# The fourth product of a pair moved to the head of the next pair's products

### What does this kernel compute?

```python
Wi_b = Wi[expert_idx]                       # (8, 512, 2048)
Wo_b = Wo[expert_idx]                       # (8, 2048, 512)
h = gelu(einsum('bsh,bhi->bsi', x, Wi_b) + bi_b, approximate=False)
o = einsum('bsi,bih->bsh', h, Wo_b) + bo_b
r = o + x
y = (r - mean(r)) * rsqrt(var(r) + 1e-12) * g_b + be_b
# rotation of neighbouring elements, by theta and phi of the sequence
out = stack([x0*ct + x1*st, -x0*st + x1*ct, x2*cp + x3*sp, -x2*sp + x3*cp])
```

### What was edited?

A pair's fourth product is issued ahead of the next pair's first product, except for the last pair of a batch; the two `add_tile` of a pair then stand together. ScalarE takes the gelu of a pair's second tile, then the seed of the next pair, at the head of the next pair. The direct tiles 0 and 1 of later batches go to banks SIDE and 0 in place of 0 and 1, and the seed of the first pair there no longer waits for the end of tile 1's gelu. In the first batch, tile 2's rows are added before the first pair and no longer inside it. The squares of the former batch's rows are taken after the load of the next weights' high part. VectorE takes the second half of LOWER before the low part of the next weights, and the low part of the second tile's hidden rows in the next pair.

```diff
         def seeded_ahead(b, t):
-            return t == RING + 2 if is_first(b) else t == LAG
+            return not is_first(b) and t == LAG
...
         def sum_bank(b, t):
             if not in_pair(b, t):
-                return t % RING
+                return t % RING if is_first(b) or t >= RING else (SIDE, 0)[t]
             return LOWER if t % 2 else upper(t)
...
                 product(upper(t), weights_in(b, t, 0), x_part(0, 0), onto=False).then_inc(first_summed, 1)
-                if is_first(b) and t == RING:
-                    add_tile(b, t - LAG)
...
                 if is_first(b):
                     first_group()
-                    for t in range(LAG):
+                    for t in range(LAG + 1):
                         add_tile(b, t, first=(t == 0))
...
                 for t in pair_tiles(b):
+                    if t - 2 in pair_tiles(b):
+                        fourth_product(b, t - 2)
                     six_products(b, t)
-                    if is_first(b) and t == RING:
-                        add_tile(b, t - 1)
+                    if not (is_first(b) and t == RING):
+                        add_tile(b, t - LAG, first=(t == LAG))
+                    if t + 2 not in pair_tiles(b):
                         fourth_product(b, t)
-                        continue
-                    add_tile(b, t - LAG, first=(t == LAG))
-                    fourth_product(b, t)
                     add_tile(b, t - 1)
...
             def seed_lower(b, t):
+                if t - 2 in pair_tiles(b):
+                    act.wait_ge(hidden_ready, TILES * b + t)
                 act.wait_ge(first_summed, nth(b, t))
-                if seeded_ahead(b, t):
-                    act.wait_ge(hidden_ready, TILES * b + t)
...
             def pair(b, e, t, former, last):
                 n = nth(b, t)
-                if not seeded_ahead(b, t):
+                if t - 2 in pair_tiles(b):
+                    gelu(b, e, t - 1)
+                    seed_lower(b, t)
+                    high_h(b, t - 1)
+                elif not seeded_ahead(b, t):
                     seed_lower(b, t)
...
-                gelu(b, e, t + 1)
-                if t + 2 in pair_tiles(b) and seeded_ahead(b, t + 2):
-                    seed_lower(b, t + 2)
-                high_h(b, t + 1)
+                if t + 2 not in pair_tiles(b):
+                    activate(b, e, t + 1)
...
+                    if t - 2 in pair_tiles(b):
+                        low_h(b, t - 1)
                     upper_right(b, t)
+                    if not last_pair:
+                        lower_right(b, t)
                     low_w(b, t + (LAG if early else 1))
-                    lower_right(b, t)
+                    if last_pair:
+                        lower_right(b, t)
                     low_h(b, t)
...
-                    low_h(b, t + 1)
+                    if last_pair:
+                        low_h(b, t + 1)
```

More of the change, by code:

```diff
@@ L579, in square_rows @@
             def square_rows(b, s):
+                if s > 0:
+                    act.wait_ge(squares_totalled, SB * b + s)
                 act.activation(squares[:], rows[:, s, :], ACT.Square, bias=minus_mean[:, s:s + 1],
@@ L600, in pair @@
                     high_s(b, t + 2)
[L601 to L605, removed]
                 if not last and t == TILES - LAG:
@@ L609, in pair @@
                     high_ahead(b, t + LAG)
+                if former is not None and t in (LAG, RING):
+                    if t == LAG:
+                        act.wait_ge(mean_ready, b)
+                    square_rows(former, t - LAG)
+                    square_rows(former, t - 1)
                 if not last and t == TILES - RING:
                     scale_tables(b, (cosines,))
-                gelu(b, e, t + 1)
-                if t + 2 in pair_tiles(b) and seeded_ahead(b, t + 2):
-                    seed_lower(b, t + 2)
-                high_h(b, t + 1)
-                if squared:
-                    square_rows(former, t - 1)
+                if t + 2 not in pair_tiles(b):
+                    activate(b, e, t + 1)
             def sines():
@@ L920, in batch @@
                     following = (b, t + 2) if t + 2 in pair_tiles(b) else None if last else (b + 1, LAG)
-                    early = is_first(b) and t == RING
+                    early, last_pair = is_first(b) and t == RING, t + 2 not in pair_tiles(b)
                     if early:
```

### What did one profiled run look like?

How to read it: one execution, slowest core, us unless ns; L and a number is a source line. 1 busy time by engine, 2 the same in 40 slices (tenths; PEclk the granted TensorE clock), 3 DMA queues, 4 the chain that set the end, 5 groups by cost and what they waited for, 6 DMA issues and landing times.

```text
span 692.9 us, 12584 instructions
## 1 busy us (share of the span) xinstructions
PE 684.1 (99%) x4037; PEld 605.6 (87%) x4037; DVE 581.6 (84%) x973; ACT 464.6 (67%) x752; POOL 78.1 (11%) x132
## 2 busy tenths in 40 slices
PE   8999999999999999999999999999999999999996
PEld 5899888998898988989889988889989899899884
DVE  5977598887998879988798888988889888889767
ACT  6765768658676577666776577675677666776661
POOL 0020003200032000320002200112001210013003
PEclk9999999999999999999999999999999999999998
DMA  6856244644447344493434935448453483335701
GB/s 199 270 159 168 92 151 140 192 157 131 149 161 194 125 150 151 136 240 106 140 134 150 243 106 161 133 153 204 136 164 109 162 211 111 106 111 196 196 17 61
DMA packets 40457, 105.24 MB, mean 152 GB/s; under 512 B 4466, under 2 KB 6642, under 8 KB 40434
## 3 DMA queue, kind: packets, MB, share of 16 engines
q1 hardware_dynamic: 35394, 96.03, 42.1%
q0 software_dynamic: 4608, 8.39, 7.1%
q10 hardware_dynamic: 432, 0.53, 0.3%
HBM read 96.54 MB, written 8.39 MB: 151 GB/s over the span
## 4 chain that ended last, share of the span: by engine, by line
PE 98%; DMA 0%; SPq 0%; DVE 0%; ACT 0%; issue 0%; POOLq 0%; POOL 0%; ACTq 0%
PE row_bank L330 17%; PE row_bank L331 17%; PE row_bank L332 17%; PE h_bank L351 13%; PE h_bank L353 13%; PE h_bank L352 13%; PE h_bank L330 3%; PE h_bank L332 3%; PE h_bank L331 3%; PE h_bank L425 0%; DMA w_raw<-weights_dram 0%; SPq L289 0%; PE h_bank L429 0%; DVE result L839 0%; ACT squares L580 0%
## 5 line engine op out<-in xcount | busy, mean ns | idle before, releaser
L330 PE MATMUL row_bank<-w_high,h_high 128*128 128x512 f32 x504 | 197.4, 392 | 0.0
L331 PE MATMUL row_bank<-w_low,h_high 128*128 128x512 f32 x504 | 197.2, 391 | 0.0
L332 PE MATMUL row_bank<-w_high,h_low 128*128 128x512 f32 x504 | 196.1, 389 | 0.0
L740 DVE TENSOR_TENSOR w_low<-w_raw,w_high 128x1024 fp32r<-128x1024 f32 x122 | 135.1, 1108 | 30.0 <-ACT w_high L530 29.5
L530 ACT CAST w_high<-w_raw 128x1024 fp32r<-128x1024 f32 x122 | 116.6, 955 | 18.4 <-PE row_bank L332 18.4
L537 ACT ACTIVATE hidden<-h_bank,bias 128x512 f32<-128x512 f32 x128 | 87.6, 684 | 39.1 <-DVE h_bank L796 22.3
L332 PEld LDWEIGHTS row_bank<-w_high,h_low 128*128 128x128 f32 x504 | 94.7, 188 | 20.6
L746 DVE TENSOR_TENSOR h_low<-hidden,h_high 128x512 fp32r<-128x512 f32 x126 | 87.1, 692 | 28.0 <-ACT h_high L543 27.4
L330 PEld LDWEIGHTS row_bank<-w_high,h_high 128*128 128x128 f32 x504 | 94.9, 188 | 16.6
L331 PEld LDWEIGHTS row_bank<-w_low,h_high 128*128 128x128 f32 x504 | 94.9, 188 | 15.6
L351 PE MATMUL h_bank<-t_high,s_high 128*128 128x256 f32 x318 | 90.6, 285 | 0.0
(11 more groups left out here) (126 smaller groups left out, 1208.4 us busy)
## 6 DMA issues: line engine op xcount, KB each, us to landing
w_raw<-weights_dram SPq DMA_DIRECT2D x124, 512.0 KB, 3.3
x_residual<-x_rows_dram SPq DMA_DIRECT2D x32, 256.0 KB, 3.5
x_residual<-params_dram POOLq DMA_DIRECT2D x32, 256.0 KB, 8.0
out_dram<-result SPq DMA_DIRECT2D x32, 256.0 KB, 3.9
x_raw<-xT_dram SPq DMA_DIRECT2D x30, 256.0 KB, 4.0
param<-params_dram SPq DMA_DIRECT2D x8, 512.0 KB, 5.6
w_raw<-weights_dram SPq DMA_DIRECT2D x7, 256.0 KB, 6.1
x_raw<-xT_dram ACTq DMA_DIRECT2D x2, 256.0 KB, 4.1
```

The source lines that it names most:

```text
L330: pe.matmul(bank, s_high, m_high, start=first, stop=False)
L331: pe.matmul(bank, s_high, m_low, start=False, stop=False)
L332: return pe.matmul(bank, s_low, m_high, start=False, stop=last)
L740: dve.tensor_tensor(low[:, part], w_raw[:, t % RING, part], as_f32(high[:, part]), ALU.subtract).then_inc(w_split, 1)
```

### How fast was the old version?

| what | value |
|---|---|
| time, median of 3 | 694.32 us (694.07 to 695.16) |
| profiled execution | 694.54 us, span 692.9 us |
| TensorE matmul busy | 684.1 us, 99% |
| VectorE busy | 581.6 us, 84% |
| ScalarE busy | 464.6 us, 67% |
| chain that ended last | TensorE 98% |
| granted TensorE clock, mean | 0.997 |

### What was expected?

The prediction took TensorE, busy 99%, to bound the kernel: 694.3 - 1.1 - 1.0 + 2.3 = 694.5 us, with some added for late VectorE work: 694.9 us, no change, between 692.2 and 698.2.

### Faster or slower?

Change in run time: +0.42%.

The changed kernel takes 697.11 us (median of 6, 696.47 to 697.55) where the kernel before takes 694.36 us in the same series (median of 6): a ratio of 1.0042, 95% interval 1.0032 to 1.0052. It is slower by 0.42%. The profiled execution took 696.92 us, with a span of 695.3 us; TensorE is still busy 99%.

A forecast was written before the change was run, and what follows sets the result against it.

The forecast's parts named there:

- TensorE bounds the kernel: Whole kernel: TensorE is busy 99% of the span; no matmul is removed, so only what stands between matmuls can change.
- Merged row runs: Row matmuls of two tiles in one run: fewer 256/512-column switches save 0.02 to 0.03 us per run, 1.1 us in all.
- The batch heads: At seven batch heads the seed no longer waits for the gelu's end, giving back most of 0.15 us: 1.0 us.
- The new wait: In 45 pairs, the second product waits for fourth product, gelu and seed: a 0.05 us stall each, 2.3 us.
- Two waits in a row: Seed in 45 pairs: chain longer by another 0.07 us, stall 0.12 us, 5.4 us in place of 2.3, time 698 us.
- VectorE and ScalarE keep their deadlines: Inside a pair, both engines still finish in time, with a few tenths of a microsecond to spare.
- late VectorE work: An allowance on top of the summed terms for VectorE finishing late, taking the forecast from 694.5 to 694.9 us.

### Why the prediction held in its range and forecast too small a loss

The main cause: in the 45 pairs that follow another pair, ScalarE's copy of the first product into the second tile's bank (the seed) comes too late for TensorE. The second product, six matmuls that add onto the bank which the copy reads, takes 0.81 us in place of 0.715, 4.2 us in all. The seed had no slack before: it started 0.91 us into the first product, and the second product's first weight load started 0.05 us after the seed's end, as it does in every kernel measured here, early or late. The change put two things ahead of it: the gelu of the former pair's second tile, and a second semaphore. In the changed kernel the gelu ends 0.99 us into the first product, and the seed starts at 1.02 us (the middle of the 45 pairs), right behind it. With the fourth product put back between the row tiles, where it stood before (gelu early), and the second semaphore kept, the seed started at 0.97 us and the second product took 0.76, 696.86 us in all; with one semaphore as well, 0.91 us and 0.71, 693.67 us against 694.01 to 694.13 us for the kernel before. A second semaphore alone, put into the kernel before, gave 0.97 us, 0.76 us and 697.71 us. So the gelu holds the seed in the changed kernel, and the second semaphore would hold it at 0.97 us if the gelu did not.

Step by step:

- *TensorE bounds the kernel, and only what stands between matmuls can move.* Right: busy 99% after as before, and the distances between matmul starts add up to the +2.38 us by which the two profiled executions differ (the medians differ by 2.75).
- *Merged row runs save 0.02 to 0.03 us each, 1.1 us.* Right in kind, a little small: the row tiles took 1.55 us less in sum (296.56 to 295.01 us); the second tile of a run takes 2.72 us where it took 2.75.
- *The batch heads give back most of a 0.15 us stall, 1.0 us.* Right: the first three products there went from 2.30 to 2.14 us, 7 x 0.16 = 1.1 us.
- *The new wait stalls 0.05 us in 45 pairs, 2.3 us.* This step failed, by size: 0.094 us and 4.2 us. It took the batch head, where the same chain stalled TensorE by 0.15 us, and subtracted 0.10 us, because a plain copy follows a product of 256 columns after 0.20 us where the gelu at the head began after 0.30; the 0.30 was held for an effect of the wider matmuls there. The gelu starts after 0.30 us in both places. The trace shows a 46 ns register instruction for the bias address ahead of each gelu; with the bias in a fixed tile the gelu started after 0.20 us, and the time fell to 695.31 us. That error alone would have made the stall 0.15 us, or 6.8 us in all, more than came. A second difference, which the prediction did not see, took 0.06 us back: at the head the seed starts 0.09 us after the gelu's end, in the changed kernel 0.03 us after it. In the trace the extra semaphore instruction of the seed starts 0.03 us after the gelu's end at the head, and in the changed kernel before the gelu's end, 0.92 us into the first product; so the one waits for the gelu, and the other for the first product. Together that is 0.15 - 0.06 = 0.09 us. It was luck that the miss was no larger.
- *Two waits in a row lengthen the chain, 0.12 us a pair, 698 us,* was named as the strongest way to slower. The price is close to what came, but not for its reason: in the changed kernel the second wait adds nothing behind the gelu's end. It costs 0.05 us where the gelu is long done. That any delay would count could be read from the kernel before: the weight load of the second product starts 0.05 us after the seed's end there as everywhere, so the seed had nothing to spare.
- *VectorE and ScalarE keep their deadlines.* Right inside the loop, but not in the first batch's first pair: there two weight casts stand ahead of ScalarE's copy of the fifth product without the row tile that used to cover them, and the sixth product took 1.15 us in place of 0.72, 0.4 us once. That is as much as the prediction added for late VectorE work, but it came from ScalarE.

The sum was then 694.9 us forecast, with no change likeliest, and 697.11 us measured: inside the range of 692.2 to 698.2, and slower by 0.42%, which is small but clear of the noise (ratio 1.0032 to 1.0052). The missing 1.9 us (4.2 - 2.3) of the stall are most of the difference of 2.2 us.

What stays open: why the fifth and sixth products also grew, by 0.8 us in sum, when the second semaphore was put into the kernel before; and what the gelu's chain would cost with a single semaphore on the seed, which no run measured.

### What carries over to other kernels?

When TensorE is full, ask of each of its waits how early it is met, measured to the weight load that precedes the waiting matmul and not to the matmul. A load that starts at a fixed distance behind the end of the work that it waits for, here 0.05 us in every run, has no slack at all, and nothing in the list of waits showed it. A hand-over through another engine that just fits has no room for one more operation, and here it had none for one more semaphore either, though that one was long met; where the order on that engine lets an earlier instruction take that wait, the late one keeps a single semaphore (693.67 us). It also matters which wait the extra instruction takes. In both orders that these kernels have, it took the wait that the code names last, going by its start: the first product's in the changed kernel (0.92 us into that product), the gelu's at the batch head of the kernel before (0.03 us after the gelu's end). Naming the long-met one last might leave the late one to the copy itself; no run tried that. A reorder that saves 0.03 us per switch pays only if every hand-over it shortens keeps its slack.

### What did the runs show of the hardware?

- A second semaphore on an instruction is not free even when it is long met: it moved the seed by 0.06 us (0.91 to 0.97 us). The extra instruction, shown with 17 ns, started when the late wait was met, at 0.91 us, and the copy 0.06 us after it.
- A weight load whose matmul waits for a semaphore starts 0.05 us after the end of the work that it waits for, with the seed at 0.91, 0.97, 1.02 or 1.55 us alike. With the seed at 0.91 us it still led its matmul by 0.11 us; at 0.97 by 0.05 us, and the product took 0.05 us more; at 1.02 us the lead was gone, and the product took 0.09 us more. With the seed 0.53 us later still, the product's own excess stayed at 0.10 us, and TensorE stood still for the rest ahead of it.
- A register instruction of 46 ns between a wait and the operation (the bias address) put the operation's start 0.10 us later (0.30 us after the first product's start with it, 0.20 us without).
